# Interleaved half-array score matmuls, and the product with the values spread over the steps

## The edit

Within a step the order of the four score matmuls was exponential g = 0, exponential g = 1, maximum g = 0, maximum g = 1. It is now exponential g = 0, maximum g = 1, maximum g = 0, exponential g = 1, so that neighbours lie on different halves of the array's rows and the bank of the second exponential score is waited for after the maximum scores. The product with the values of the key tiles 0 to 2 of a unit is cut into two calls of 256 query columns, which go to two successive steps (the second of them to a step that had no product); that of key tile 3 stays one call of 512 columns. There are so 7 calls for a unit where there were 4, with the same columns in all. The order in which ScalarE and VectorE work is unchanged.

```diff
+        COLUMNS = (slice(0, S // 2), slice(S // 2, S))
...
-                for g in range(2):
+                for g in (1, 0):
                     at = head_rows(g)
                     last_mm = mm(dve_banks("scores", m)[:, g, :], q_stack[b % 2][at, pair, qt * P:(qt + 1) * P],
                                  k_stack[b % 2][at, pair, :], start=True, stop=True)
                 last_mm.then_inc(dve_ready, 1)
 
-            def scores_for_exp(t):
+            def scores_for_exp(t, g):
                 b, s = divmod(t, SPB)
                 unit, kt, pp = t // STEPS, s % STEPS // 2, s % 2
-                if s % STEPS == 0:
+                if s % STEPS == 0 and g == 0:
                     pe.wait_ge(max_stacked[unit % 2], DMA * (unit // 2 + 1))
                 pair = PPU * (s // STEPS) + pp
-                for g in range(2):
-                    act_free("exp", t, g)
-                    at = head_rows(g)
-                    mm(act_bank("exp", t, g)[:, :], k_stack[b % 2][at, pair, kt * P:(kt + 1) * P],
-                       q_stack[b % 2][at, pair, :], start=True, stop=True).then_inc(act_ready, 1)
-
-            def probs_values(unit, kt):
+                act_free("exp", t, g)
+                at = head_rows(g)
+                mm(act_bank("exp", t, g)[:, :], k_stack[b % 2][at, pair, kt * P:(kt + 1) * P],
+                   q_stack[b % 2][at, pair, :], start=True, stop=True).then_inc(act_ready, 1)
+
+            def probs_values(unit, kt, columns):
                 b, u = divmod(unit, UNITS)
-                pe.wait_ge(act_taken, ACT_TURN["exp", STEPS * unit + 2 * kt + 1, 1] + 1)
-                if kt == 0 and unit > 0:
-                    pe.wait_ge(pv_taken, unit)
+                if columns.start == 0:
+                    pe.wait_ge(act_taken, ACT_TURN["exp", STEPS * unit + 2 * kt + 1, 1] + 1)
+                    if kt == 0 and unit > 0:
+                        pe.wait_ge(pv_taken, unit)
                 for j in range(HPU):
-                    last_mm = mm(ps_pv[VW * j:VW * (j + 1), :], vals[b % 2][:, kt, HPU * u + j, :],
-                                 probs[:, 2 * kt + j // 2, j % 2, :], start=kt == 0, stop=kt == T - 1)
-                last_mm.then_inc(pv_done, 1)
+                    last_mm = mm(ps_pv[VW * j:VW * (j + 1), columns], vals[b % 2][:, kt, HPU * u + j, :],
+                                 probs[:, 2 * kt + j // 2, j % 2, columns],
+                                 start=kt == 0 and columns.start == 0, stop=kt == T - 1)
+                if columns.stop == S:
+                    last_mm.then_inc(pv_done, 1)
 
             def step(t):
                 if t >= 0:
-                    scores_for_exp(t)
+                    scores_for_exp(t, 0)
...
                 if 0 <= t + LEAD < ALL:
                     scores_for_max(t + LEAD)
-                if t % STEPS in (3, 5, 7) and t > 0:
-                    probs_values(t // STEPS, (t % STEPS - 3) // 2)
-                if t % STEPS == 1 and t > STEPS:
-                    probs_values(t // STEPS - 1, T - 1)
+                if t >= 0:
+                    scores_for_exp(t, 1)
+                kt, part = divmod((t - 3) % STEPS, 2)
+                if t >= 3 and kt < T - 1:
+                    probs_values((t - 3) // STEPS, kt, COLUMNS[part])
+                elif t >= 3 and part == 0:
+                    probs_values((t - 3) // STEPS, kt, slice(0, S))
...
-            probs_values(B * UNITS - 1, T - 1)
+            probs_values(B * UNITS - 1, T - 2, COLUMNS[1])
+            probs_values(B * UNITS - 1, T - 1, slice(0, S))
```

## The program it belongs to

```python
attn = jnp.einsum('bhqd,bhkd->bhqk', query, key) / scale   # 8 x 16 x 512 x 512
attn = jax.nn.softmax(attn, axis=-1)
out = jnp.einsum('bhqk,bhkd->bhqd', attn, value)
...
x = x + attention(xn) + ffn(xn)
```

## Where the time went without the edit

| | |
|---|---|
| median of three runs | 475.46 us |
| the profiled execution, its span | 475.18 us, 473.4 us |
| TensorE busy | 407.2 us (86%) |
| VectorE busy | 360.3 us (76%) |
| ScalarE busy | 310.4 us (66%) |
| GpSimd busy | 208.5 us (44%) |
| TensorE in 208 to 262 us, about one batch | 49.45 of 54 us busy, granted clock 1.00 |
| TensorE idle before exponential scores, most of it for ScalarE's `probs` | 35.6 us, 30.4 us |
| the chain that ended last, by engine | PE 67%, ACT 13%, issue 8%, DVE 7% |

### Its profile

The page is one execution under the profiler, slowest core; times in us unless marked ns, Lnnn a source line. Parts: engine busy times, 40 slices in busy tenths (PEclk is TensorE's granted clock), DMA queues, the critical chain, the costliest instruction groups (busy, mean ns, idle before and its releaser), DMA issues.

```text
span 473.4 us, 7277 instructions
## 1 busy us (share of the span) xinstructions
PE 407.2 (86%) x2500; PEld 122.1 (26%) x2500; DVE 360.3 (76%) x388; ACT 310.4 (66%) x617; POOL 208.5 (44%) x335
## 2 busy tenths in 40 slices
PE   5658698999899898989899889989899889888874
PEld 3223132312232132312232132312232223111213
DVE  5656978878787878788787878698787878888304
ACT  2210377768766877668676777677776877877880
POOL 8973732562473643452564544363465342100100
PEclk9967799999999999999999999999999999999996
DMA  5150230005310351015210351025210432002111
GB/s 164 31 113 1 70 92 27 26 28 159 105 48 22 105 141 50 27 51 154 87 49 22 104 141 52 24 81 139 73 49 25 116 106 69 27 28 61 63 45 39
DMA packets 37113, 33.33 MB, mean 70 GB/s; under 512 B 9876, under 2 KB 30612, under 8 KB 36948
## 3 DMA queue, kind: packets, MB, share of 16 engines
q1 hardware_dynamic: 36212, 32.08, 23.5%
q10 hardware_dynamic: 864, 0.79, 0.8%
HBM read 8.74 MB, written 10.48 MB: 41 GB/s over the span
## 4 chain that ended last, share of the span: by engine, by line
PE 67%; ACT 13%; issue 8%; DVE 7%; POOL 3%; DMA 1%; ACTq 0%; POOLq 0%
PE ps_pv L518 26%; PE ps_exp L509 16%; ACT probs L654 11%; PE ps_max L496 7%; DVE neg_max L775 4%; PE ps_max L451 3%; PE ps_exp L451 3%; PE ps_exp L466 2%; PE ps_max L433 2%; PE ps_max L438 2%; PE ps_max L446 2%; PE ps_max L442 2%; PE ps_exp L427 1%; ACT pv L661 1%; ACT xT L617 1%
## 5 line engine op out<-in xcount | busy, mean ns | idle before, releaser
L775 DVE TENSOR_REDUCE neg_max<-ps_max 128x2 f32<-128x1024 f32 x256 | 306.2, 1221 | 44.9 <-PE ps_max L496 44.5
L654 ACT ACTIVATE probs<-ps_exp 128x512 f32<-128x512 f32 x512 | 271.1, 605 | 64.5 <-PE ps_exp L509 64.3
L509 PE MATMUL ps_exp<-q_stack,k_stack 64*128 64x512 bf16 x512 | 135.5, 389 | 35.6 <-ACT probs L654 30.4
L518 PE MATMUL ps_pv<-probs,vals 128*32 128x512 f32 x1024 | 136.4, 605 | 0.1
L496 PE MATMUL ps_max<-k_stack,q_stack 64*128 64x512 bf16 x512 | 116.7, 387 | 7.7 <-DVE neg_max L775 5.9
L509 PEld LDWEIGHTS ps_exp<-q_stack,k_stack 64*128 64x128 bf16 x512 | 33.2, 93 | 197.9 <-ACT probs L654 148.6
L880 POOL TENSOR_TENSOR max_cols<-neg_max,zeros 128x16 bf16<-128x16 f32 x32 | 7.0, 219 | 134.5 <-DVE neg_max L775 134.4
L518 PEld LDWEIGHTS ps_pv<-probs,vals 128*32 128x32 f32 x1024 | 20.1, 108 | 50.7 <-ACT probs L654 26.5
L661 ACT ACTIVATE pv<-ps_pv 128x512 f32<-128x512 f32 x32 | 19.1, 596 | 19.0 <-PE ps_pv L518 18.9
L496 PEld LDWEIGHTS ps_max<-k_stack,q_stack 64*128 64x128 bf16 x512 | 26.1, 95 | 19.9 <-DVE neg_max L775 13.3
L943 POOL TENSOR_TENSOR attnT<-num,rden 128x512 f32<-128x512 f32 x7 | 8.9, 1266 | 39.4 <-DMA rden<-rden_spill 39.4
(11 more groups left out here) (105 smaller groups left out, 345.0 us busy)
## 6 DMA issues: line engine op xcount, KB each, us to landing
pv_spill<-pv SPq DMA_DIRECT2D x31, 256.0 KB, 2.0
k_stack<-parts SPq DMA_DIRECT2D x48, 128.0 KB, 3.1
q_stack<-parts SPq DMA_DIRECT2D x42, 128.0 KB, 2.9
x_in<-x_dram SPq DMA_DIRECT2D x8, 256.0 KB, 3.8
out_dram<-y SPq DMA_DIRECT2D x8, 256.0 KB, 2.3
num<-pv_spill SPq DMA_DIRECT2D x7, 256.0 KB
rden<-rden_spill SPq DMA_DIRECT2D x7, 256.0 KB
q_stack<-max_rows SPq DMA_DIRECT2D x32, 32.0 KB, 1.9
```

The costliest lines, as they stand in the source:

```text
L509: mm(act_bank("exp", t, g)[:, :], k_stack[b % 2][at, pair, kt * P:(kt + 1) * P], q_stack[b % 2][at, pair, :], start=True, stop=True).then_ ...
L518: last_mm = mm(ps_pv[VW * j:VW * (j + 1), :], vals[b % 2][:, kt, HPU * u + j, :], probs[:, 2 * kt + j // 2, j % 2, :], start=kt == 0, stop ...
L654: activation(probs[:, t % STEPS, g, :], act_bank("exp", t, g)[:, :], ACT.Exp, scale=SCALE).then_inc(act_taken, 1)
L775: vec.tensor_reduce(neg_max[unit % 2][:, :, c // T, c % T], dve_banks("scores", m)[:, :, :], AX_X, ALU.max, negate=True).then_inc(dve_take ...
```

## Expected

VectorE was to limit steps without side jobs, TensorE those with them. 5 us from plain stretches, 3 from the end, 10 from waits beside side jobs, less 12 for the split: about 6 us less, 470 us, 8 in 10 between 461 and 480.

## Timing with the edit

The kernel now needs 5.9% less time.

The changed kernel takes 447.42 us (median of four runs, 445.64 to 450.58) where the kernel before took 475.64 us beside it (475.27 to 477.76). The ratio is 0.9413, with a 95% interval of 0.9383 to 0.9442: about 28 us less. The forecast was 470 us, with a range of 461 to 480.

What follows compares the result with a forecast made beforehand.

Steps and rivals of the forecast that it cites:

- the waits between TensorE and ScalarE that it named: Steps without side jobs: the two engines wait in turn, 2.60 us for two steps; split and later bank wait end most.
- VectorE as the limit that would cap the gain: Steps without side jobs: VectorE's maximum takes 1.221 us a step, 2.44 a pair, say 2.5 with handoffs, and then limits.
- The 3 us forecast for the last batch: Last batch, with fewer side jobs and no maximum left in its last 15 steps: about 3 us less there.
- The price of a further visit of TensorE to the product: Each of some 56 added product calls where TensorE is the limit costs 0.1 to 0.25 us, 6 to 14 us.
- 0.1 us for each pair of plain steps, about 0.6 us a batch and 5 us in all: Six pairs of steps without side jobs in each batch: 0.1 us less each, 5 us from these stretches in the sum.
- 12 us for the split against 10 us given back beside side jobs: Steps with side jobs: the split calls cost 12 us, shorter waits for banks give back 10 us.
- the 1 to 1.5 forecast: Steps with side jobs: of TensorE's idle time, 1 to 1.5 us a batch comes back, 8 to 12 us in all.
- a filling of the shorter product: Each added product call: its own filling costs perhaps 0.1 us, an estimate, beside about 0.09 us for entering the product.
- The rival forecast of 481 us: Split calls cost the full 0.25 us, TensorE's waits were mostly harmless: about 481 us; slower by over 0.5% had 0.27.

## Afterwards

### Why the prediction was wrong

The direction of the forecast held, and so did the waits between TensorE and ScalarE that it named; the size did not, nor did VectorE as the limit that would cap the gain. 470 us were forecast with a range of 461 to 480, 447.4 were measured.

**The main cause.** In steps without side jobs the kernel before ran at the pace of a ring of waits, not of an engine: the product with the values (0.99 us of TensorE), the exponential scores behind it, ScalarE's exponential of 0.6 us that frees a bank, the second exponential score, the maximum scores, and the next product. That took 2.60 us for two steps at its shortest, and the 12 plain steps of a batch took 16.8 us, while no engine was busy for more than 14.9 us of it. With the product split over the steps and nothing else changed the 12 steps took 14.74 us and the kernel 452.1 us against 475.7; with the order of the scores alone 15.55 us and 464.2 us; with both 13.92 us and 447.4 us. Seven such stretches are 19.8 of the 24.6 us by which the span of the profiled executions fell.

**What was right.** That TensorE and ScalarE wait for each other in turn, and that the split and the later wait end most of it, is what the runs show. The 3 us forecast for the last batch were 4.0. The price of a further visit of TensorE to the product, put at 0.1 to 0.25 us, is 0.25 us between scores in the trace, and 0.14 by estimate beside a side job.

**The step that failed: 0.1 us for each pair of plain steps, about 0.6 us a batch and 5 us in all, because VectorE would then limit.** The stretch gave 2.9 us a batch, 0.48 for a pair, and 19.8 us in all. The trace of the kernel before left room for more: in the plain stretch TensorE stood idle for 2.25 us of 16.81. Two sizes in the step were off. First, 2.60 us was the shortest pair, taken for all: the mean is 16.80 divided by 6, 2.80 us, since pairs in which ScalarE also copies the finished product or the transposed maxima take up to 3.10. Second, the floor was set at 2.5 us for two of VectorE's maxima with handoffs, from the recorded 1.221 us; maxima in a row start 1.13 us apart, so that a pair needs 2.26, and with TensorE's and ScalarE's waits it took 2.32. The difference of 2.80 and 2.32 is what was measured, that of 2.60 and 2.50 what was forecast. That VectorE would be the limit was wrong as well: with the maximum over half the keys, which took VectorE's busy time there from 13.87 to 8.13 us, the plain stretch of the changed kernel stayed at 13.87 us. TensorE and ScalarE keep it there.

**A step that came out better: 12 us for the split against 10 us given back beside side jobs, a net loss of 2 us.** It was a net gain: the first six stretches with side jobs fell by 2.3 us in sum, that of the seventh batch by 1.4. In such a stretch TensorE had 2.3 us idle (33.45 busy of 35.75) and has 1.2 after (33.98 of 35.20), so that 1.1 us a batch came back, near the 1 to 1.5 forecast, while the busy time rose by 0.5 us and not by the 1.5 that 12 us in all come to. What a visit costs in the steps with side jobs was not measured by itself. The cost was also laid in part to a filling of the shorter product; with the product cut in two but both halves left in one step, the kernel took 476.3 us against 476.0. As far as these runs show, the cost comes only where scores stand between the halves.

**The other side.** The rival forecast of 481 us, if the split costs its full price of 0.25 us a call and TensorE's waits were mostly harmless, failed on its second half: the price was the full one between scores, and the waits were the time.

### What to carry to other kernels

When no engine is full in a stretch, add up the chain from one waypoint to the same waypoint again; its period is the pace, the largest piece in it is what to split, and taking a piece out of it (here 0.21 us of maximum scores, six times a batch) gives back just that piece. Take the gain from the mean length of the stretch and not from its best period, and the floor from the start-to-start distance of operations in a row and not from the recorded duration of one. A cut of a product costs little by itself (0.01 us here); what is to be priced is how often TensorE changes between shapes of work (0.25 us here).

### What the runs showed of the hardware that was not expected

- Two calls of 256 columns in a row take 1.01 us where one of 512 takes 1.00; with scores between them the same halves cost 0.25 us more.
- Maxima over 1,024 float32 elements start every 1.13 us in a row although each is recorded with 1.217 us; with 512 elements one is recorded with 0.69 us. Four exponentials of 512 columns in a row take 2.07 us, 0.48 us from start to start, although one is recorded with about 0.6 us.
- Which half of the array's rows the maximum scores use in relation to their neighbours made no difference: 448.8 us of span in both orders at the same clock.
- The mean granted clock differs between executions of one kernel: 0.948 in one of four of the changed kernel and 0.964 to 0.966 in the others, 0.954 to 0.969 over twenty of the kernel before. In the changed kernel's profiled execution the lower level lasted 34 us of the first 65, against 20 us of the first 59 before; the reason is open, and so is whether the change has a part in it.
